# Tap 7 of a deformable convolution gathered in column groups, and the last tap split around the turned sum

### Which function is being tuned?

```python
off = _conv2d(x, offset_w, offset_b, S, PAD)          # (dy, dx) for each of 9 taps
sampled = _bilinear_gather(x, py, px)                 # n, c, 9, h, w
y = jnp.einsum('ncphw,ocp->nohw', sampled, deform_w.reshape(COUT, CIN, P))
inv = jax.lax.rsqrt(running_var + BN_EPS)
y = (y - running_mean[None, :, None, None]) * (gamma * inv)[None, :, None, None] + beta[None, :, None, None]
return y * jax.nn.sigmoid(y)
```

### What does the change do?

Tap 7 joins the turned group (TURNED is 8). Its M is gathered by four matmuls, and YG is copied behind it. Tap 8 alone is direct, chunk by chunk: chunk 0 opens the bank, the turned sum is added, and chunk 1 closes it. DVE makes the M of tap 8 in two operations of 128 x 512, each of which counts up m_ready.

```diff
-TURNED = 7
+TURNED = 8
@@
-            def gather_direct(t):
-
-                if t == TURNED:
-                    pe.wait_ge(abs_ready, CHUNKS)
-                pe.wait_ge(m_ready, t + 1)
-                for ch in range(NC2):
-                    for h in range(SH):
-                        for b in range(NB):
-                            at = HALF * h + C * b
-                            mm = pe.matmul(bank(B_X1)[at:at + C, 0:L], Z[:, b, ch, t * C:(t + 1) * C],
-                                           MB[:, t % M_RING, ch, b * L:(b + 1) * L],
-                                           start=(t == TURNED and ch == 0),
-                                           stop=(t == K2 - 1 and ch == NC2 - 1), skip_group_check=True)
-                mm.then_inc(gather_done, 1)
+            def gather_direct(t, ch):
+
+                pe.wait_ge(m_ready, t + ch + 1)
+                for h in range(SH):
+                    for b in range(NB):
+                        at = HALF * h + C * b
+                        mm = pe.matmul(bank(B_X1)[at:at + C, 0:L], Z[:, b, ch, t * C:(t + 1) * C],
+                                       MB[:, t % M_RING, ch, b * L:(b + 1) * L],
+                                       start=(ch == 0), stop=(ch == NC2 - 1), skip_group_check=True)
+                return mm
@@
             gather(5)
             gather(6)
-            gather_direct(7)
+            gather(7)
+            pe.wait_ge(abs_ready, CHUNKS)
+            gather_direct(8, 0)
 
             pe.wait_ge(yg_ready, 1)
             pe.wait_ge(ld_wide, 16)
             pe.matmul(bank(B_X1)[:, 0:L], WIDE[:, W_SUMCH, :], YG[:, :], start=False, stop=False, skip_group_check=True)
-            gather_direct(8)
+            gather_direct(8, 1).then_inc(gather_done, 1)
@@
-                dve.tensor_tensor(
-                    MB[:, t % M_RING, :, :], bank(HAT_BANKS[t % 2] + 1, 2).rearrange("p (c n) -> p c n", c=NC2),
-                    WX[:, t % 2, :].unsqueeze(1).to_broadcast([P, NC2, NB * L]), ALU.mult).then_inc(m_ready, 1)
+                for chs in ((0, NC2),) if t < K2 - 1 else ((0, 1), (1, NC2)):
+                    dve.tensor_tensor(
+                        MB[:, t % M_RING, chs[0]:chs[1], :],
+                        bank(HAT_BANKS[t % 2] + 1, 2).rearrange("p (c n) -> p c n", c=NC2)[:, chs[0]:chs[1], :],
+                        WX[:, t % 2, :].unsqueeze(1).to_broadcast([P, chs[1] - chs[0], NB * L]), ALU.mult).then_inc(m_ready, 1)
```

### What does the profiler show before the change?

How to read it: one execution, slowest core, us unless ns; L and a number is a source line. 1 busy time by engine, 2 the same in 40 slices (tenths; PEclk the granted TensorE clock), 3 DMA queues, 4 the chain that set the end, 5 groups by cost and what they waited for, 6 DMA issues and landing times.

```text
span 76.0 us, 1304 instructions; the slowest of 8 cores (75.3 to 76.0 us)
## 1 busy us (share of the span) xinstructions
PE 67.8 (89%) x432; PEld 43.6 (57%) x432; DVE 56.1 (74%) x106; ACT 49.0 (65%) x102; POOL 24.8 (33%) x49
## 2 busy tenths in 40 slices
PE   5999999679999999996999969979999998997940
PEld 2323756454554577773875747748885774754510
DVE  4452888998693087789999999999997278269720
ACT  1569499997332535999899995969941368229500
POOL 7930006883999321171000003334213005002200
DMA  0889999940000000034343000000000000000001
GB/s 6 223 119 251 289 262 231 230 82 9 0 0 4 0 0 0 0 69 114 72 103 70 0 0 0 0 4 0 9 0 0 0 0 0 0 0 0 0 0 35
DMA packets 2902, 4.14 MB, mean 55 GB/s; under 512 B 880, under 2 KB 2448, under 8 KB 2768
## 3 DMA queue, kind: packets, MB, share of 16 engines
q1 hardware_dynamic: 2704, 4.00, 22.7%
q10 hardware_dynamic: 192, 0.06, 0.3%
HBM read 3.21 MB, written 0.07 MB: 43 GB/s over the span
## 4 chain that ended last, share of the span: by engine, by line
PE 60%; DVE 14%; issue 13%; ACT 7%; POOL 2%; POOLq 1%; DVEq 0%
PE PSUM L635 7%; PE PSUM L433 5%; PE PSUM L483 5%; PE PSUM L514 5%; DVE HST L1144 4%; PE PSUM L837 3%; PE PSUM L474 3%; PE PSUM L444 3%; PE PSUM L791 3%; PE PSUM L613 3%; PE PSUM L819 3%; PE PSUM L502 2%; PE PSUM L595 2%; DVE MN L1187 2%; PE PSUM L829 2%
## 5 line engine op out<-in xcount | busy, mean ns | idle before, releaser
L1144 DVE TENSOR_TENSOR_SCAN HST<-DA,DBX 128x512 f32<-128x512 f32 x10 | 12.4, 1236 | 0.5 <-ACT DA L947 0.3
L1093 DVE TENSOR_TENSOR MB<-PSUM,WX 128x1024 f32<-128x1024 f32 x9 | 10.8, 1221 | 1.4 <-ACT WX L871 1.0
L635 PE MATMUL PSUM<-HC,WIDE 128*128 128x256 f32 x40 | 10.2, 382 | 0.0
L613 PE MATMUL PSUM<-BC,SELBC 128*128 128x256 bf16 x40 | 6.8, 273 | 1.4 <-DVE DBX L1130 0.5
L635 PEld LDWEIGHTS PSUM<-HC,WIDE 128*128 128x128 f32 x40 | 6.9, 190 | 1.0 <-DVE HC L1160 0.2
L333 POOL TENSOR_TENSOR HS<-AB,HS 64x256 f16<-64x256 f32 x7 | 4.6, 674 | 7.3 <-DVE HS L1084 7.0
L871 ACT ACTIVATE WX<-PSUM 128x512 f32<-128x512 f32 x9 | 5.3, 597 | 2.6 <-PE PSUM L474 2.6
L1130 DVE TENSOR_TENSOR DBX<-PSUM,U 128x512 f32<-128x512 f32 x10 | 6.7, 667 | 0.0
L433 PE MATMUL PSUM<-WARM 128*128 128x512 bf16 x14 | 5.7, 524 | 0.9 <-POOL WARM L309 0.9
L1155 DVE TENSOR_TENSOR HC<-HST,PSUM 128x512 f32<-128x512 f32 x9 | 6.1, 676 | 0.0
L613 PEld LDWEIGHTS PSUM<-BC,SELBC 128*128 128x128 f16 x40 | 3.4, 97 | 4.5 <-DVE HC L1155 1.2
(11 more groups left out here) (197 smaller groups left out, 148.0 us busy)
## 6 DMA issues: line engine op xcount, KB each, us to landing
WIDE<-in_wide SPq DMA_DIRECT2D x1, 1216.0 KB, 9.7
SMALLW<-in_small SPq DMA_DIRECT2D x1, 416.0 KB, 11.4
DTG<-DT SPq DMA_DIRECT2D x6, 64.0 KB, 2.1
U<-UP SPq DMA_DIRECT2D x6, 64.0 KB, 2.0
SELBC<-in_selbc SPq DMA_DIRECT2D x1, 256.0 KB, 11.1
FIRST<-in_first SPq DMA_DIRECT2D x1, 252.0 KB, 3.3
SELXY<-in_selxy SPq DMA_DIRECT2D x1, 192.0 KB, 4.6
SELPH<-in_selph SPq DMA_DIRECT2D x1, 192.0 KB, 5.6
```

Source lines behind the costliest of these rows:

```text
L613: mm = pe.matmul(bank(to)[:, j * L:(j + 1) * L], SELBC[:, SJ * t + SU * u + j, :], scan_order(BC[:, g, :], g), start=True, stop=True)
L635: mm = pe.matmul(to, WIDE[:, W_SUMC if g < NG else W_SUMH, :], scan_order(HC[:, n % 2, j, :], g), start=(n == 0 and j == 0), stop=last)
L1093: dve.tensor_tensor(MB[:, t % M_RING, :, :], bank(HAT_BANKS[t % 2] + 1, 2).rearrange("p (c n) -> p c n", c=NC2), WX[:, t % 2, :].unsqueeze ...
L1144: dve.tensor_tensor_scan(HST[:, i, :, :].rearrange("p s n -> p (s n)"), DA[:, n % DA_RING, :, :].rearrange("p s n -> p (s n)"), DBX[:, i, ...
```

### How fast was the old version?

| | before |
|---|---|
| time, median of 3 (lowest to highest) | 77.89 us (77.81 to 77.94) |
| the profiled execution's own time | 77.75 us |
| its span on the slowest core | 76.0 us (cores: 75.3 to 76.0) |
| granted TensorE clock of the cores | 0.998 to 1.000 |
| PE busy | 67.8 us (89%) |
| DVE busy | 56.1 us (74%) |
| ACT busy | 49.0 us (65%) |
| chain that ended last | PE 60%, DVE 14%, issue 13%, ACT 7% |

### What was predicted before the run?

The prediction took TensorE to bound the stretch: 0.43 us of matmuls saved less 0.15 for the later sum gives 0.28, so 77.89 becomes 77.61 us; with some loss later, 77.64, range 77.47 to 77.88.

### Did it help?

The edit hardly moved the run time (-0.46%).

| | before | after |
|---|---|---|
| time, median of 8 runs (lowest to highest) | 77.88 us (77.67 to 78.18) | 77.52 us (77.33 to 77.70) |
| ratio to before, 95% interval | 1 | 0.9954 (0.9935 to 0.9973) |
| the profiled execution's own time | 77.75 us | 77.49 us |
| its span on the slowest core (all cores) | 76.0 us (75.3 to 76.0) | 75.7 us (75.0 to 75.7) |
| PE busy, records | 67.8 us, 432 | 67.5 us, 424 |

The kernel became faster by 0.36 us, and the interval allows 0.21 to 0.51. The page shows the eight matmul records that are gone and the one DVE operation that came.

A forecast was written before the change was run, and what follows sets the result against it.

The forecast's parts named there:

- TensorE bounds the stretch, without a break: Tap 7 to step weights: the chain of waits stays on TensorE, through tap 7 (0.86 us), turned sum (0.63), tap 8 (1.00).
- Half of tap 7 goes, 0.43 us: Tap 7 on TensorE: four of its eight matmuls are removed, half of 0.86 us, so 0.43 us.
- The 0.50: Tap 8 behind the turned sum: only its second half remains, 0.50 us less than 1.00; halves reckoned at 0.43 to 0.50.
- YG comes later and the sum with it, by 0.08 to 0.15 us: Turned sum's start: YG, released behind tap 7, is ready at about 23.92, so the sum starts 0.08 to 0.15 us later.
- The rival: Turned sum: YG binds with its earlier 0.41 us lag, sum 0.43 us later, kernel 77.99 us; chance of slower 0.08.
- Half of tap 8 runs under the copy, on half an M: Tap 8's first half runs during ACT's YG copy, needing only half an M, ready by about 22.3 + 0.7.
- The split of M as a small cost: DVE, making tap 8's M in two operations: costs perhaps 0.1 us, where DVE has slack.
- Some of the gain is lost later: After the step weights: some of the 0.28 us may be lost, so likeliest time 77.64 us, not 77.61.

### Why was the prediction right?

**The cause.** Turning tap 7 takes four float32 matmuls, 0.43 us, off TensorE, which alone set the end of the stretch from the gather of taps 5 and 6 to the step weights, the work that follows tap 8. It also makes YG, the copy by ACT that the turned sum reads, end later, and TensorE now waits for it: 0.14 us are lost there. It pays because half of tap 8 runs ahead of that sum: with all of tap 8 behind it the kernel became slower. And 0.24 of the 0.29 us gained need M, the tap's product that DVE makes, in halves. The length of the stretch fell from 3.49 to 3.20 us on the median core. The kernel went from 77.88 to 77.52 us, ratio 0.9954 (0.9935 to 0.9973). The prediction was 77.64 us, with 77.47 to 77.88 as its range.

**TensorE bounds the stretch, without a break.** Right. With tap 7 left direct and only tap 8 split around the sum, TensorE had the same work in another order, and the length stayed at 3.49 us (77.90 us, ratio 1.0009, 0.9986 to 1.0032). Nothing else in the stretch gave time back.

**Half of tap 7 goes, 0.43 us.** Right. From the turned sum to the step weights the distance fell from 1.63 us (23.83 to 25.46) to 1.20 (24.01 to 25.21), so 0.43 less stands behind the sum. The prediction had given 0.43 to 0.50 and reckoned with the smaller size. The 0.50, half of tap 8's 1.00, was too much: eight records that end at a change of the matmul's shape take 0.57, as the last section shows. The Trainium skill, TensorE: Matmul & The Clock Gate, "Part 3: Packing small matmuls — row/col tiling", says that matmuls with few output columns run at the same time when their outputs lie in different groups of 32 partitions. The trace agrees: 8 records of such a gather take 0.43 to 0.44 us of the stream (16 took 0.86 in the chain of waits of before, 24 take 1.31 from 22.01 to 23.32 after), and the two records of one full-width matmul take as long: 0.44 us from one to the next, 28.78 to 29.22, behind the convolution.

**YG comes later and the sum with it, by 0.08 to 0.15 us.** Right. The sum started 2.00 us into the stretch instead of 1.86, 0.14 later. The prediction found 0.08 and widened it to 0.15 because TensorE's ends are modelled. The need for it was simpler: it had counted from the sum's place in the chain of waits, 23.90, and in the timeline of before the sum starts at 23.83. The copy ended at 23.95 and TensorE began at 24.01, which is the 0.06 that was read from another ACT result. The rival, that YG binds with the 0.41 us that lay between its end and the sum before, is refuted by this: before, TensorE was still at tap 7 in that time.

**Half of tap 8 runs under the copy, on half an M.** Right, and it carries more than the prediction said. With all of tap 8 behind the sum, TensorE had as few matmuls and stood still for 0.55 us; the length was 3.65 us and the kernel took 78.17 us against 77.96 of the kernel before beside it, ratio 1.0048 (1.0023 to 1.0074). Turning tap 7 alone would thus have been a loss.

**The split of M as a small cost.** Mis-weighed. The prediction named half an M as ready at about 23.0 and the split as 0.1 us where DVE has slack, and did not say what a whole M would have cost. The split's own price was as small as said: the last two taps' M took DVE 2.62 us instead of 2.55. With M in one operation the length was 3.44 us, and the kernel took 78.00 us, ratio 1.0006 (0.9980 to 1.0031). DVE's whole M ended at 23.54, and TensorE could start the tap only at 23.67, where in the change it starts at 23.32. The direct tap 7 had hidden that late M. So 0.24 of the 0.29 us need the M in halves.

**Some of the gain is lost later.** Wrong, in the safe direction. The prediction worked out 0.28 us and put the likeliest time 0.03 above that sum. From the step weights to the output's store it is 48.12 us before and 48.13 after, so all 0.29 us arrived. That gives 77.59; the median was 77.52, having moved by 0.36, and the 0.07 between them no trace explains. 0.29 lies inside the interval of 0.21 to 0.51.

**What the change left.** With the sum put last, behind both halves of tap 8, the length was 2.92 us and the kernel took 77.33 us, ratio 0.9937 (0.9914 to 0.9960). By the working in the last section, half of that further 0.28 us is the wait for YG and half is one change of matmul shape fewer.

### What carries over to other kernels?

When two conditions hold back the same work, removing one alone gives nothing: here fewer matmuls alone cost 0.16 us, the split alone gave 0, and both together gave 0.29. Before shortening the engine that sets the end, list when each of its next inputs is ready (here YG at 23.95 and the whole M at 23.54) and put independent work in the gap, cutting the last producer into pieces if need be. Where the profile says that a matmul waited for an engine which had been done for some 0.3 us, look at what TensorE itself was doing.

### What did the runs show of the hardware?

Two full-width matmuls behind the convolution, from the timeline of the kernel after, 28 to 30 us (PEld is the weight load):

```profile
28.78 0.60 PE L673 MATMUL PSUM<-X1P,SMALLW 128*128 128x256 f32 x2
...
29.00 0.41 PEld L674 LDWEIGHTS PSUM<-X1P,SMALLW 128*128 128x128 f32 x2
29.22 0.60 PE L674 MATMUL PSUM<-X1P,SMALLW 128*128 128x256 f32 x2
```

They follow each other after 0.44 us, with the weights loaded 0.22 ahead. That is a stream without a change of shape.

- A change of the matmul's shape is a seam on TensorE. Between gathers of the same shape (128*32) the next weights are loaded ahead: at 23.11 for a matmul at 23.32 in the kernel after. Where the shape changes, the first weight load starts with the matmul, not ahead of it: 23.83 and 23.83 for the turned sum before, though its YG was done at 23.49, and 25.21 and 25.21 for the step weights after. Sixteen records take 0.89 us up to a gather of the same shape (21.97 to 22.86 before), and 1.00 us up to the step weights (24.46 to 25.46). The sum, two records of such a full-width matmul, takes 0.63 us up to the next shape (24.01 to 24.64), where 0.44 is the stream. So a seam costs 0.11 to 0.19 us here. The Trainium skill, TensorEngine Tiling (Array Packing), "Key Properties", says that changing the tiling mode drains TensorE, while changing only the tile does not; the traces agree.
- That prices the kernel with the sum last. From the gather of taps 5 and 6 to the step weights it needs 2.92 us, and the change needs 3.20. The change waits 0.14 us for YG: as many records lie ahead of its sum as in the kernel before, and the sum starts 2.00 us after the gather instead of 1.86. The other 0.14 us is the seam between the sum and the second half of tap 8: the eight records of this half take 0.57 us up to the step weights (24.64 to 25.21), and 0.43 in the stream.
- Everything behind the step weights moves with them: 48.12 to 48.14 us from there to the store in all six kernels by the medians. Two cores of the 48 are apart, with 48.23 and 48.43 us. The cores differ in when they start the gather of taps 5 and 6 instead: 21.31 to 21.97 us in the profile of before, 21.34 to 22.01 in the one after. That spread of 0.7 us is larger than the whole gain, so the length from that gather to the step weights on each core was the measure to use here, more than the span.
